# Four small changes of order at the start and in the expert stage of an attention and expert kernel

### Which function is being tuned?

```python
xn = layernorm(x)
s = complex_attention(xn)                       # Wq Wk Wv Wo with biases, softmax over 512 keys
z = layernorm(xn) * ln1_g + ln1_b
q, k, v = z @ wq, z @ wk, z @ wv                # 16 heads of 8
bd = q . (pe @ wp)[i - j]                       # sin/cos of the lag
att = softmax((q . k + bd) / sqrt(8))
src = xn + (att @ v) @ wo
x2 = layernorm(src) * ln2_g + ln2_b
sel = sigmoid(x2 @ sel_w)                       # 32 experts
gate = sel where among the token's 4 largest, else 0
h = relu(einsum('bsd,edh->bseh', x2, keys))
g = silu(src + einsum('bseh,ehd,bse->bsd', h, values, gate))
out = x + s * g
```

### What does the change do?

One warming matmul less is issued at the start. The two halves of the tables are loaded by different queues, the cosines by ScalarE's as before, the sines by SyncE's ahead of the main weights. The first pair of broadcast gate rows is sent as two transfers of one row, each with a semaphore of its own. TensorE begins picking gate rows after the hidden product of expert 9 instead of 10, and VectorE does five stored gatings instead of four ahead of its loop. The second batch of own weights is copied at tick 5 of the first quad instead of front step 6. One semaphore of VectorE becomes part of its chain counter.

```diff
-WARM = 4
+WARM = 3
...
-ROWS_AHEAD = 4
+ROWS_AHEAD = 5
...
             at = n % len(sent_room)
+            if e == STORED:
+                return sent_room[at][:, 0, :], (s["first_sent"], 16)
             return sent_room[at][:, (e - STORED) % SENT, :], (s_sent[at], 16 * (n // len(sent_room) + 1))
...
-            for name, src in (("first", first_in), ("front", front_in), ("back", back_in), ("main", main_in),
-                              ("key_b", key_b_in), ("late", late_in)):
+            for name, src in (("first", first_in), ("front", front_in), ("back", back_in)):
+                eng.dma_start(packs[name], src).then_inc(s[f"{name}_in"], 16)
+            eng.dma_start(sin_u, tables_in[:, S:2 * S]).then_inc(s["tables_in"], 16)
+            for name, src in (("main", main_in), ("key_b", key_b_in), ("late", late_in)):
                 eng.dma_start(packs[name], src).then_inc(s[f"{name}_in"], 16)
...
-                if m == 6:
-                    own_weights(1)
...
                     moves(TICKS * q + n)
+                    if q == 0 and n == 5:
+                        own_weights(1)
...
+                if n == 0:
+                    eng.dma_start(sent_room[0][:, 0, :], spill_gate[e, :].partition_broadcast(P)).then_inc(s["first_sent"], 16)
+                    eng.dma_start(sent_room[0][:, 1, :], spill_gate[e + 1, :].partition_broadcast(P)).then_inc(s_sent[0], 16)
+                    continue
                 eng.dma_start(sent_room[at], spill_gate[e:e + SENT, :].partition_broadcast(P)).then_inc(s_sent[at], 16)
...
-                if k == STORED:
+                row = k + ROWS_AHEAD - STORED - 4
+                if row == 0:
                     wait("pick_done", 1)
                     wait("gateT_done", 1)
-                if k >= STORED:
-                    gate_row(k - STORED)
+                if row >= 0:
+                    gate_row(row)
...
-                        wait("tables_in", 16)
+                        wait("tables_in", 32)
...
-            eng.tensor_copy(gateT[0:E], gate_rows).then_inc(s["gateT_hi"], 1)
-            wait("gateT_hi", 1)
+            chain(eng.tensor_copy(gateT[0:E], gate_rows))
...
-            for name, src in (("turn", turn_in), ("key_a", key_a_in), ("tables", tables_in)):
+            for name, src in (("turn", turn_in), ("key_a", key_a_in)):
                 eng.dma_start(packs[name], src).then_inc(s[f"{name}_in"], 16)
+            eng.dma_start(cos_u, tables_in[:, 0:S]).then_inc(s["tables_in"], 16)
```

More of the change, by code:

```diff
@@ L268, in build @@
                  "attnT_ps attnT_ready wo_ps src2_done bvar brstd z2_ready z2T_ps x2T_ready x2_hi_done "
-                 "x2_lo_done logit_ps esel_done dve_chain gate_ready gateT_ps gateT_hi gateT_done hid_ps "
+                 "x2_lo_done logit_ps esel_done dve_chain gate_ready gateT_ps first_sent gateT_done hid_ps "
                  "relu_done gsel_ps stored_gated fused_gated hid_hi_done hid_lo_done held_hi_done held_lo_done "
```

### What does the profiler show before the change?

The page is one execution under the profiler, slowest core; times in us unless marked ns, Lnnn a source line. Parts: engine busy times, 40 slices in busy tenths (PEclk is TensorE's granted clock), DMA queues, the critical chain, the costliest instruction groups (busy, mean ns, idle before and its releaser), DMA issues.

```text
span 163.6 us, 2451 instructions; the slowest of 8 cores (162.0 to 163.6 us)
## 1 busy us (share of the span) xinstructions
PE 155.6 (95%) x775; PEld 107.1 (65%) x775; DVE 119.3 (73%) x239; ACT 102.8 (63%) x197; POOL 101.3 (62%) x90
## 2 busy tenths in 40 slices
PE   5998999999999999999999999999998999999980
PEld 2356775775564747477455636987875888888970
DVE  3638999999596979789673872568587875699154
ACT  3076989989468776778585955617764491486021
POOL 5694778499679684799830330260069999997021
PEclk9999999999999999999999999999999999999997
DMA  4993451333130301213120234000047998000001
GB/s 126 244 276 131 129 156 35 85 128 95 63 120 20 98 0 33 87 30 104 53 92 1 83 115 129 2 0 2 20 115 264 298 400 318 14 4 0 0 0 66
DMA packets 7765, 16.10 MB, mean 98 GB/s; under 512 B 1156, under 2 KB 2632, under 8 KB 7752
## 3 DMA queue, kind: packets, MB, share of 16 engines
q1 hardware_dynamic: 7176, 14.76, 28.1%
q10 hardware_dynamic: 576, 1.18, 2.6%
HBM read 13.58 MB, written 0.85 MB: 88 GB/s over the span
## 4 chain that ended last, share of the span: by engine, by line
PE 68%; DMA 14%; issue 8%; POOL 3%; DVE 3%; ACT 2%; ACTq 1%; POOLq 0%; DVEq 0%; SPq 0%
PE ps_score L749 8%; PE ps_acc L763 7%; PE ps_score L750 7%; DMA tables_pack<-in_tables 7%; PE ps_guard L705 6%; PE ps_turn L705 4%; DMA k_b<-spill_gate 4%; PE ps_acc L970 3%; PE ps_acc L967 3%; PE ps_acc L968 3%; PE ps_guard L690 2%; PE ps_turn L690 2%; PE ps_turn L944 2%; PE ps_score L944 2%; PE ps_score L950 2%
## 5 line engine op out<-in xcount | busy, mean ns | idle before, releaser
L1089 DVE TENSOR_REDUCE rowmax<-ps_guard 128x1 f32<-128x512 f32 x34 | 22.7, 682 | 8.1 <-PE ps_guard L705 7.9
L1528 POOL TENSOR_TENSOR u_b<-rot_a,u_a 78x512 fp32r<-78x512 f32 x16 | 20.8, 1301 | 10.6 <-ACT u_a L1341 10.5
L1516 POOL TENSOR_TENSOR rot_a<-rot_a,rot_b 128x512 f32<-128x512 f32 x16 | 20.5, 1282 | 5.0 <-DVE rot_b L1085 4.8
L749 PE MATMUL ps_score<-u_a,k_a 128*128 128x512 f32 x56 | 23.0, 412 | 0.1
L750 PE MATMUL ps_score<-u_b,k_b 107*128 107x512 f32 x56 | 22.2, 396 | 0.0
L1582 POOL TENSOR_TENSOR u_b<-prob,u_a 128x512 fp32r<-128x512 f32 x12 | 15.2, 1296 | 10.0 <-ACT u_a L1467 9.8
L1089 DVE TENSOR_REDUCE rowmax<-ps_turn 128x1 f32<-128x512 f32 x30 | 19.9, 682 | 0.1
L1412 ACT ACTIVATE prob<-ps_score 128x512 f32<-128x512 f32 x28 | 16.5, 596 | 4.5 <-PE ps_score L750 4.0
L1412 ACT ACTIVATE over_vals<-ps_score 128x512 f32<-128x512 f32 x24 | 14.1, 594 | 7.2 <-PE ps_score L750 7.2
L763 PE MATMUL ps_acc<-prob,vhead 128*32 128x512 f32 x64 | 16.5, 604 | 0.0
L749 PEld LDWEIGHTS ps_score<-u_a,k_a 128*128 128x128 f32 x56 | 10.5, 188 | 6.6 <-issue 2.3
(11 more groups left out here) (270 smaller groups left out, 403.1 us busy)
## 6 DMA issues: line engine op xcount, KB each, us to landing
k_b<-spill_gate SPq DMA_DIRECT2D x6, 512.0 KB, 7.1
k_a<-spill_gate SPq DMA_DIRECT2D x5, 512.0 KB, 10.7
stage<-in_keys SPq DMA_DIRECT2D x8, 256.0 KB, 3.0
stage<-in_values SPq DMA_DIRECT2D x8, 256.0 KB, 3.1
u_b<-u_a SPq DMA_DIRECT2D x8, 112.0 KB
prob<-in_main SPq DMA_DIRECT2D x1, 643.0 KB, 11.0
tables_pack<-in_tables ACTq DMA_DIRECT2D x1, 512.0 KB, 10.7
spill_k<-u_b SPq DMA_DIRECT2D x2, 256.0 KB, 2.2
```

The source lines that it names most:

```text
L749: mm(o, k_a[:, slot(h), keys_at], u_a[:, slot(h), :], start=True, stop=False)
L1089: eng.tensor_reduce(rowmax[:, n // TICKS, n % TICKS:n % TICKS + 1], work["guard", n][0], X, ALU.max)\
L1516: eng.tensor_tensor(rot_a[:, h % 2, :], rot_a[:, h % 2, :], rot_b[:, h % 2, :], ALU.add)\
L1528: eng.tensor_tensor(u_b[0:D, slot(h), :], rot_a[0:D, h % 2, :], u_a[0:D, slot(h), :].bitcast(F32), ALU.subtract).then_inc(s["u_lo_done"], 1)
```

### What were the times without the change?

| | |
|---|---|
| time, median of 3 runs | 165.34 us (165.16 to 166.27) |
| profiled execution, its own time | 165.42 us |
| span of that execution, slowest core | 163.6 us (8 cores: 162.0 to 163.6) |
| granted TensorE clock, by core | 0.991 to 0.998 |
| TensorE busy | 155.6 us (95%) |
| VectorE, ScalarE, GpSimd busy | 119.3, 102.8, 101.3 us |
| chain that ended last | PE 68%, DMA 14%, issue 8%, POOL 3%, DVE 3% |
| DMA pieces of the chain | tables_pack<-in_tables 7%, k_b<-spill_gate 4% |

### What did the forecast say?

Two short waits, for the tables at the start and the first gate rows in the expert stage, were taken to bound the kernel. Gains of 0.3 and 0.9 us summed to 1.2 us, 164.1 us; predicted 164.2 us, range 163.2 to 165.4.

### Faster or slower?

New time over old: 0.9958, so close to no change.

The change made the kernel slightly faster: 164.87 us as a median against 165.55 us, a ratio of 0.9958 with a 95% interval of 0.9944 to 0.9972. In the profiled execution of the changed kernel the slowest core spans 162.8 us (core 7), and the one of before 163.6 us (core 6).

What follows compares the result with a forecast made beforehand.

Steps and rivals of the forecast that it cites:

- 0.3 us for the start of the kernel: Start of the kernel: gain counted for sending the tables by two queues, with nothing counted for the warming product.
- 0.9 us for the expert stage: Expert stage: gain counted from the single first row landing early and the picked rows starting one expert earlier.
- The warming product that goes buys nothing.: Start: no gain, transposes wait for normalised tokens, not TensorE; idle time ahead of them grows from 0.34 to about 1.2 us.
- Tables by two queues: Start: tables land before about 12.45 us, when the first product with them could start, ending a 1.05 us wait; 0.3 us.
- Single first row: Expert stage: half the bytes land near 122 us, before anything asks for them; 0.9 us counted together with the picked rows.
- Picked rows earlier: Expert stage: one more stored gating on VectorE sets the limit, about 123.6 instead of 124.38 us; TensorE 0.2 us further on.
- Weights moved at tick 5: Copy of own weights: the move costs nothing, since they are first read about nine ticks later.
- The clock as the way to end slower: Gap before the transposes: TensorE's clock falls, 3 us more, 167.1 us; chance of slower by over 1% 0.07.

### Why the prediction came near, and which of its steps were wrong

The prediction said 164.2 us with a range up to 165.4, 0.7% faster; measured were 164.87 us and 0.42%. The time lay in the range, but the sum was made of the wrong terms: 0.3 us for the start of the kernel and 0.9 us for the expert stage.

The main cause of the gain is the changed start. With only the warming matmul taken out and the tables sent by two queues the ratio was 0.9961 (0.9939 to 0.9984), as much as with the whole change; by estimate that is 0.6 us of the 165.4 us of before. Of the two the warming matmul, which the prediction had put at nothing, is the larger part by the core spans: alone it gave 0.9976 (0.9953 to 0.9998) and 0.28 us off their mean, the tables alone 0.04 us. The picked rows that start one expert earlier gave as much alone, 0.9979 (0.9952 to 1.0006) and 0.29 us, but in the whole change the first row sent singly seems to stand against them: without it the changed kernel came to 0.9926 (0.9903 to 0.9949).

- **"The warming product that goes buys nothing."** Wrong. The step rested on the slowest core, where TensorE stood idle for 0.34 us ahead of the transposes. There the eight warming passes took 5.09 us. On six of the eight cores they took longer, 6.69 us on core 1, and the transposes began right behind them without idle time, up to 8.19 us, while the tokens were ready earlier. With three warming matmuls a core whose tokens came at the same time began its transposes at 6.79 us. What ended the wait on one core was not what ended it on most. Nor did the idle time grow to 1.2 us on the slowest core after, where it was 0.63 us: its six passes took 5.49 us.
- **Tables by two queues: 0.3 us.** The mechanism was right: the wait of 1.05 us on the tables is gone in the profile after, and the idle time ahead of the first guard product fell from 0.49 to 0.18 us. But only two of eight cores had that wait before, so the term was too large for the kernel: alone the tables gave 0.9989 (0.9967 to 1.0012), 0.04 us of the mean core span. Two queues do not rule the wait out: in the changed kernel with the first rows sent as a pair one core waited 1.10 us for the tables.
- **Single first row: landing near 122 us by half of the bytes, and 0.9 us gained with the picked rows.** This step failed. On the slowest core of the changed kernel the single row was issued at 117.30 us and took 6.2 us, against 6.87 us for the pair, and landed at 123.5 us. On the kernel before with this part alone the ratio was 0.9989 (0.9966 to 1.0011), and four cores still waited for the first row, by up to 1.20 us. With the pair put back into the changed kernel no core waited for the first rows. Over the ten kernels profiled, a single first row landed 5.34 us after its issue in the mean of the cores and a pair 5.51 us; the second of two single rows was there only 6.65 us after the issue of the first, and 7 of 32 cores waited for it, where none of 48 waited for the second row of a pair.
- **Picked rows earlier: a new limit at 123.6 us, with 0.2 us of TensorE's work done by then.** The limit was placed well: the fused gating of the slowest core began at 123.71 us. But the prediction left it to the single row to take the wait away. The runs point to the picked rows: the extra stored gating fills time in which VectorE would wait. Taken back out of the changed kernel, the ratio rose from 0.9958 to 0.9988, with overlapping intervals; on the kernel before they left a wait on two cores, by 0.59 and 1.23 us, instead of three.
- **Weights moved at tick 5: nothing.** The profiles agree: from the first guard product to the first hidden product the cores took 92.67 us before and 92.64 us after, in the mean. The move was not tried alone.
- **The clock as the way to end slower.** It did not come. The four transposes behind the longer gap took 1.01 us after as before, the turn product behind them 0.72 us against 0.73 us, and the granted clock of the cores was 0.992 to 1.000, that is the higher of the two levels.

That the time came near was luck, as two errors balanced: the 0.9 us of the expert stage brought nothing that can be measured beside the start, and the start brought about twice the 0.3 us written down for it, as the warming had been put at zero. Whether the single row costs what the picked rows give stays open. Beside the changed start the mean core spans were 0.24 and 0.27 us higher with it, but the first of these pairs differs in the moved weights too and the second was not timed side by side; on the kernel before, the spans with it were level.

### What carries over to other kernels?

The page shows one core. Where eight cores do the same work and the slowest counts, look for what ends a wait on every core before a term is called zero: a warming stretch can end early on the core shown and late on the others. Halving the bytes of a transfer need not halve its time: here, in the mean, the first half landed 0.17 us earlier than the whole had, and the second half 1.14 us later. Work put in front of the reader can hide a landing that a smaller transfer does not bring forward.

### What did the runs show of the hardware?

**A core that issues after its neighbour waits longer.** Over the ten profiles, taking the cores in pairs 0 and 1, 2 and 3, and so on, the first gate rows landed 4.1 us after their issue in the mean where the core issued them at least 0.3 us before its neighbour (23 cases), and 6.3 us where it issued them at least 0.3 us after (23 cases), one row and two taken together. With the cores paired otherwise (0 with 2, 1 with 3, 4 with 6, 5 with 7) the two means are 4.9 and 6.2 us, so the partner matters. Every core's times count from its own first instruction; the traces do not show that two cores start together. The windows of 1 us in the kernel before show it on cores 6 and 7 (columns: window, its length, TensorE clock, DMA share, GB/s); core 7 issued at 116.5 us, core 6 at 117.4 us:

```profile
core 6: us, , PEclk, DMA share, GB/s
...
118.00:119.00 1.00, 1.00 0.00 0
119.00:120.00 1.00, 1.00 0.16 45
120.00:121.00 1.00, 1.00 0.46 135
```

```profile
core 7: us, , PEclk, DMA share, GB/s
...
118.00:119.00 1.00, 1.00 0.67 270
119.00:120.00 1.00, 1.00 0.74 291
120.00:121.00 1.00, 1.00 1.01 414
```

While core 7 moves 270 to 414 GB/s, core 6 moves nothing at first and then 45 and 135. The Trainium skill, page HBM Reference, at its head, says that this memory is "Shared between NeuronCore pairs"; the trace fits that, in that the order within these pairs matters most. That the sharing is the cause was not tried by itself.

**The warming takes a different time on each core.** Eight passes of the same kernel took 5.09 us on core 6 and 6.69 us on core 1 of one execution. On both a pass took 1.06 us or more at first and 0.59 us at the end: on core 6 from the fifth pass on, on core 1 only in the eighth. The granted clock in the rows of both cores is 1.00 all the while. The Trainium skill, page TensorE: Matmul & The Clock Gate, Part 1, says that the number of matmuls run at the lower clock varies from run to run of the same kernel; the two cores of one execution fit that, but no granted clock here shows the change. A warming stretch has to be sized for the core where it takes longest.
